# Norm chains of a transformer layer ordered tile by tile, with shifts on VectorE and another projection order

## The diff under test

Middle: the statistics of the attention output, the residual and its statistics are done for tile 0 and then for tile 1, and not for both tiles step by step. The shifts are made on VectorE, which waits for the root first. Tile 1 is normalised one half on VectorE, one half on ScalarE. GpSimd's update of `x1` comes after both tiles are normalised. The last projections of tile 0 come before three of tile 1. End: VectorE makes the shift of each tile as soon as its root is there, and the peak after that of tile 0; GpSimd makes both roots before its addition; SyncE reads the peak and branches before it waits for the stores.

```diff
@@ -55,8 +55,8 @@
 STACK = (16 * (PASSES + 1), 16 * PASSES)
 
 FIRST_NORM = TT
-SECOND_NORM = FIRST_NORM + SLOTS
-OUT_NORM = SECOND_NORM + SLOTS
+SECOND_NORM = FIRST_NORM + 1
+OUT_NORM = FIRST_NORM + 2 * SLOTS
 STATS = 4
 KB = 1024
 
@@ -374,16 +374,18 @@
             sp.dma_start(w_max_row[:], w_max_p[:]).then_inc(w_row_ready, 16)
             for t in range(SLOTS):
                 store_out(0, t)
-            for t in range(SLOTS):
-                sp.wait_ge(out_stored[t], 16 * OH)
             sp.wait_ge(w_peak_ready, 1)
             with sp.If(sp.value_load(w_peak[0:1, 0:1].bitcast(I32), min_val=0) > EXACT_BITS):
+                for t in range(SLOTS):
+                    sp.wait_ge(out_stored[t], 16 * OH)
                 for j in range(IT):
                     load_hidden(1, j)
                 for t in range(SLOTS):
                     store_out(1, t)
                 for t in range(SLOTS):
                     sp.wait_ge(out_stored[t], 2 * 16 * OH)
+            for t in range(SLOTS):
+                sp.wait_ge(out_stored[t], 16 * OH)
 
 
         @block.tensor
@@ -492,7 +494,10 @@
                 ahead[O_FIRST + k] = early[len(early) * k // steps:len(early) * (k + 1) // steps]
             ahead[HEADS] = [(1, 1, c) for c in range(WO_EARLY)]
             ahead[LAST - 1] = [(t, n, GROUPS - 2) for t, n in ((0, 0), (0, 1), (1, 0))]
-            ahead[LAST - 1] += [(1, 1, c) for c in range(WO_EARLY, GROUPS - 1)]
+            ahead[LAST - 1] += [(1, 1, c) for c in range(WO_EARLY, WO_EARLY + 2)]
+            ahead[LAST - 1] += [(0, n, KC - 1) for n in range(OH)]
+            ahead[LAST - 1] += [(1, 1, c) for c in range(WO_EARLY + 2, GROUPS - 1)]
+            ahead[LAST - 1] += [(1, n, KC - 1) for n in range(OH)]
 
             def fill(m, part):
 
@@ -574,12 +579,6 @@
                                              res[t][:, c * P:(c + 1) * P], ident[:])
                     if c % 4 == 3:
                         tr.then_inc(y_tr, 1)
-
-
-            for t in range(SLOTS):
-                for n in range(OH):
-                    project_out(t, n, KC - 1)
-
 
 
             for _ in range(KEEP_WARM):
@@ -799,14 +798,20 @@
                     gu_high(0, j, w)
                 wd_high(0, j)
 
+            def normalized(t, n):
+                at, norm = slice(n * N, (n + 1) * N), (SECOND_NORM + SLOTS * t) % STATS
+                nc.scalar.activation(res[t][:, at], x1[t][:, at], ACT.Identity, bias=shift[:, 1, t:t + 1],
+                                     scale=rstd[:, norm:norm + 1]).then_inc(y_ready[t], 1)
+
             act.wait_ge(res_added, OH)
             act.wait_ge(y_shift_ready, 1)
             for n in range(OH):
-                at = slice(n * N, (n + 1) * N)
-                nc.scalar.activation(res[0][:, at], x1[0][:, at], ACT.Identity, bias=shift[:, 1, 0:1],
-                                     scale=rstd[:, SECOND_NORM % STATS:SECOND_NORM % STATS + 1]).then_inc(y_ready[0], 1)
-            for t in range(SLOTS):
-                y_high(t)
+                normalized(0, n)
+            y_high(0)
+            act.wait_ge(res_added, SLOTS * OH)
+            act.wait_ge(y_shift_ready, 2)
+            normalized(1, 1)
+            y_high(1)
             for j in range(EARLY, GU_RING - 1):
                 for w in range(2):
                     gu_high(0, j, w)
@@ -843,6 +848,12 @@
                 nc.vector.tensor_scalar(var_eps[:, n:n + 1], mean_var[:, n, 1:2], EPS, None, ALU.add).then_inc(var_ready, 1)
                 norms[0] += 1
                 return norms[0] - 1
+
+            def shift_of(norm, k, t):
+
+                n = norm % STATS
+                dve.wait_ge(rstd_ready, norm + 1)
+                return nc.vector.tensor_scalar(shift[:, k, t:t + 1], mean_var[:, n, 0:1], rstd[:, n:n + 1], -1.0, ALU.mult, ALU.mult)
 
             def halves_of(tile):
                 return [tile[:, n * N:(n + 1) * N] for n in range(OH)]
@@ -1009,10 +1020,20 @@
                     scale_add(x1[t][:, at], o_bank[t][n][:], norm, res[t][:, at]).then_inc(res_added, 1)
                 return statistics(halves_of(x1[t]), [(res_added, OH * t + n + 1) for n in range(OH)])
 
-            first = [attention_norm(t) for t in range(SLOTS)]
-            second = [residual(t, first[t]) for t in range(SLOTS)]
-
-            normalize(res[1], x1[1], second[1], y_ready[1])
+            first, second = [], []
+            for t in range(SLOTS):
+                first.append(attention_norm(t))
+                second.append(residual(t, first[t]))
+                if t == 0:
+                    shift_of(second[t], 1, t).then_inc(y_shift_ready, 1)
+
+            dve.wait_ge(rstd_ready, second[1] + 1)
+            n = second[1] % STATS
+            nc.vector.tensor_scalar(res[1][:, 0:N], x1[1][:, 0:N], mean_var[:, n, 0:1], rstd[:, n:n + 1],
+                                    ALU.subtract, ALU.mult).then_inc(y_ready[1], 1)
+            shift_of(second[1], 1, 1).then_inc(y_shift_ready, 1)
+            for t in range(SLOTS):
+                shift_of(first[t], 0, t).then_inc(x1_shift_ready, 1)
             for t in range(SLOTS):
                 low_rows(y_banks[t], yt_hi, yt_lo, t, yt_hi_ready, yt_lo_ready)
             for j in range(EARLY):
@@ -1055,6 +1076,11 @@
                             dve.wait_ge(down_done, (run + 1) * IT)
                         nc.vector.tensor_tensor(res[t][:, at], o_bank[t][h][:], sd_row[:, at], ALU.mult).then_inc(ffn_out, 1)
                     norm = statistics(halves_of(res[t]), [(ffn_out, SLOTS * OH * run + OH * t + h + 1) for h in range(OH)])
+                    shift_of(norm, 2, t).then_inc(out_shift_ready, 1)
+                    if run == 0 and t == 0:
+
+                        dve.wait_ge(w_row_ready, 16)
+                        nc.vector.tensor_reduce(w_peak[:], w_max_row[:], AX.X, ALU.max).then_inc(w_peak_ready, 1)
                 def add_residual(t, h):
                     at = slice(h * N, (h + 1) * N)
                     nc.vector.tensor_tensor(res[t][:, at], res[t][:, at], x1[t][:, at], ALU.add).then_inc(out_ready[t], 1)
@@ -1079,8 +1105,6 @@
             nc.vector.tensor_reduce(w_max_p[:], w_max[:], AX.X, ALU.max).then_inc(w_max_ready, 1)
             dve.wait_ge(sd_loaded, 16)
             finish(0)
-            dve.wait_ge(w_row_ready, 16)
-            nc.vector.tensor_reduce(w_peak[:], w_max_row[:], AX.X, ALU.max).then_inc(w_peak_ready, 1)
             dve.wait_ge(w_peak_ready, 1)
             with dve.If(dve.value_load(w_peak[0:1, 0:1].bitcast(I32), min_val=0) > EXACT_BITS):
                 for j in range(GU_RING - 1):
@@ -1101,21 +1125,11 @@
                     nc.gpsimd.tensor_tensor(rstd[:, n:n + 1], var_eps[:, n:n + 1], neg_half[:], ALU.pow).then_inc(rstd_ready, 1)
                     norms[0] += 1
 
-            def shift_of(norm, k, t):
-
-                n = norm % STATS
-                pool.wait_ge(rstd_ready, norm + 1)
-                return nc.gpsimd.tensor_scalar(shift[:, k, t:t + 1], mean_var[:, n, 0:1], rstd[:, n:n + 1], -1.0, ALU.mult, ALU.mult)
-
             def finish(run):
-                for t in range(SLOTS):
-                    inverse_roots(1)
-                    shift_of(OUT_NORM + SLOTS * run + t, 2, t).then_inc(out_shift_ready, 1)
-                    if t == 0:
-
-                        pool.wait_ge(x1_ready, 1)
-                        pool.wait_ge(out_scaled, (OH + 1) * run + 1)
-                        nc.gpsimd.tensor_tensor(res[0][:, 0:N], res[0][:, 0:N], x1[0][:, 0:N], ALU.add).then_inc(out_ready[0], 1)
+
+                inverse_roots(SLOTS)
+                pool.wait_ge(out_scaled, (OH + 1) * run + 1)
+                nc.gpsimd.tensor_tensor(res[0][:, 0:N], res[0][:, 0:N], x1[0][:, 0:N], ALU.add).then_inc(out_ready[0], 1)
 
             def low_wv(k):
                 pool.wait_ge(wv_hi_ready, k + 1)
@@ -1188,15 +1202,14 @@
                     nc.gpsimd.tensor_scalar(bo_hi[:], bo_row[:], 1.0, 1.0, ALU.mult, ALU.mult).then_inc(bo_hi_ready, 1)
                     pool.wait_ge(bo_hi_ready, 1)
                     nc.gpsimd.tensor_tensor(bo_lo[:], bo_row[:], bo_hi[:].bitcast(F32), ALU.subtract).then_inc(bo_lo_ready, 1)
-            inverse_roots(SLOTS + 1)
-            shift_of(SECOND_NORM, 1, 0).then_inc(y_shift_ready, 1)
-            inverse_roots(1)
+            inverse_roots(2 * SLOTS)
+            pool.wait_ge(x1_shift_ready, SLOTS)
             for t in range(SLOTS):
 
-                shift_of(FIRST_NORM + t, 0, t).then_inc(x1_shift_ready, 1)
-                pool.wait_ge(x1_shift_ready, t + 1)
                 pool.wait_ge(y_ready[t], OH)
+            for t in range(SLOTS):
                 nc.gpsimd.tensor_scalar(x1[t][:], x1[t][:], shift[:, 0, t:t + 1], 1.0, ALU.add, ALU.mult).then_inc(x1_ready, 1)
+            pool.wait_ge(x1_ready, SLOTS)
             finish(0)
             pool.wait_ge(w_peak_ready, 1)
             with pool.If(pool.value_load(w_peak[0:1, 0:1].bitcast(I32), min_val=0) > EXACT_BITS):
```

## The program it belongs to

```
x = x + layernorm(attention(layernorm(x)))      # 32 heads of 32, ALiBi, causal, output projection + bias
x = x + layernorm(ffn(layernorm(x)))
ffn(y) = (silu(y @ w_gate.T * s_gate) * (y @ w_up.T * s_up)) @ w_down.T * s_down    # 2752 hidden, int32 weights
layernorm(x) = (x - mean) / sqrt(var + 1e-5)
```

## Baseline

| engine | busy us | share of the span |
|---|---|---|
| TensorE (PE) | 351.5 | 89% |
| TensorE weight load (PEld) | 307.3 | 78% |
| VectorE (DVE) | 257.7 | 65% |
| ScalarE (ACT) | 208.0 | 53% |
| GpSimd (POOL) | 128.0 | 32% |

### Profiler output for the unedited kernel

How to read it: one execution, slowest core, us unless ns; L and a number is a source line. 1 busy time by engine, 2 the same in 40 slices (tenths; PEclk the granted TensorE clock), 3 DMA queues, 4 the chain that set the end, 5 groups by cost and what they waited for, 6 DMA issues and landing times.

```text
span 395.5 us, 6128 instructions; the slowest of 8 cores (383.9 to 395.5 us)
## 1 busy us (share of the span) xinstructions
PE 351.5 (89%) x2148; PEld 307.3 (78%) x2148; DVE 257.7 (65%) x473; ACT 208.0 (53%) x359; POOL 128.0 (32%) x111
## 2 busy tenths in 40 slices
PE   1699979499999999897699979799999999999980
PEld 1488869388898889786577858599999999999950
DVE  4694026448557567868368767999977777777353
ACT  1532025436464566666377846468676567654311
POOL 0738647165455353558274700400000000000002
PEclk9999999889999999999699999989999999999995
DMA  6930775846426364776759050999999788610003
GB/s 171 353 121 2 191 190 206 228 133 186 123 63 193 102 165 147 204 206 194 240 158 304 29 161 0 283 319 338 342 340 348 287 302 291 232 32 2 1 0 110
DMA packets 27131, 72.15 MB, mean 182 GB/s; under 512 B 5477, under 2 KB 10741, under 8 KB 24406
## 3 DMA queue, kind: packets, MB, share of 16 engines
q1 hardware_dynamic: 27098, 71.73, 58.3%
HBM read 64.38 MB, written 7.42 MB: 182 GB/s over the span
## 4 chain that ended last, share of the span: by engine, by line
PE 64%; DVE 10%; DMA 8%; issue 8%; ACT 4%; POOL 3%; SPq 1%; DVEq 0%; ACTq 0%; POOLq 0%
PE bank L608 22%; PE bank L630 10%; PE bank L433 10%; PE bank L409 9%; PE bank L555 5%; DMA w_raw<-in_w_qk 3%; PE bank L534 3%; DVE probs L955 3%; PE bank L479 2%; DMA wv_raw<-in_w_v 2%; ACT pt_hi L722 2%; PE bank L526 2%; DVE bn L840 2%; DMA qk_dram<-qk_parts 1%; DMA k_stack<-qk_dram 1%
## 5 line engine op out<-in xcount | busy, mean ns | idle before, releaser
L977 DVE TENSOR_TENSOR pt_lo<-bank,pt_hi 128x256 fp32r<-128x256 f32 x64 | 35.6, 558 | 39.5 <-ACT pt_hi L722 38.3
L1101 POOL TENSOR_TENSOR rstd<-var_eps,neg_half 128x1 f32<-128x1 f32 x10 | 5.5, 549 | 158.5 <-DVE var_eps L843 158.5
L715 ACT ACTIVATE probs<-probs,neg_max 128x256 f32<-128x256 f32 x64 | 38.1, 613 | 28.3 <-DVE neg_max L955 26.4
L921 DVE TENSOR_REDUCE w_max<-gu_raw 128x1 f32<-128x1024 int32 (+1 forms) x44 | 51.9, 1184 | 0.0
L608 PE MATMUL bank<-yt_hi,gu_hi 128*128 128x256 f32 (+1 forms) x352 | 50.1, 286 | 0.7 <-ACT yt_hi L751 0.7
L608 PE MATMUL bank<-yt_lo,gu_hi 128*128 128x256 f32 (+1 forms) x352 | 50.1, 286 | 0.0
L608 PEld LDWEIGHTS bank<-yt_hi,gu_hi 128*128 128x128 f32 (+1 forms) x352 | 47.1, 192 | 2.5 <-ACT yt_hi L751 0.9
L955 DVE CUSTOM_DVE_ANT_0 probs<-bank,mask 128x256 f32<-128x256 f32 x64 | 33.1, 551 | 23.3 <-PE bank L526 22.1
L608 PEld LDWEIGHTS bank<-yt_lo,gu_hi 128*128 128x128 f32 (+1 forms) x352 | 46.0, 193 | 0.0
L739 ACT ACTIVATE gu_hi<-gu_raw 128x1024 fp32r<-128x1024 int32 (+1 forms) x44 | 44.9, 1029 | 0.0
L1130 POOL TENSOR_TENSOR w_lo<-w_raw,w_hi 128x1024 fp32r<-128x1024 f32 x16 | 39.3, 2457 | 1.3
(11 more groups left out here) (96 smaller groups left out, 720.7 us busy)
## 6 DMA issues: line engine op xcount, KB each, us to landing
gu_raw<-in_w_gu SPq DMA_DIRECT2D x21, 1024.0 KB, 9.9
wd_raw<-in_w_down SPq DMA_DIRECT2D x21, 512.0 KB, 11.0
w_raw<-in_w_qk SPq DMA_DIRECT2D x16, 512.0 KB, 6.5
k_stack<-qk_dram SPq DMA_DIRECT2D x24, 256.0 KB, 5.6
wv_raw<-in_w_v SPq DMA_DIRECT2D x8, 512.0 KB, 8.7
qk_dram<-qk_parts SPq DMA_DIRECT2D x16, 256.0 KB, 2.6
wo_raw<-in_w_out SPq DMA_DIRECT2D x8, 512.0 KB, 7.7
q_stack<-qk_dram SPq DMA_DIRECT2D x24, 128.0 KB
```

What stands on the lines that cost most here:

```text
L715: nc.scalar.activation(pr, pr, ACT.Exp, bias=neg_max[:, m % 2, i:i + 1], scale=-1.0).then_inc(exp_done, 1)
L921: nc.vector.tensor_reduce(top, src, AX.XY if w < 2 else AX.X, ALU.max, apply_absolute_value=True).then_inc(seen, 1)
L977: nc.vector.tensor_tensor(pt_lo[n % 2][at], tr_bank[i][:, 0:WIDTH[i]].rearrange("p (j q) -> p j q", q=P), pt_hi[n % 2][at].bitcast(F32), A ...
```

## Expected

The bound was the chains over VectorE, GpSimd and ScalarE that TensorE waits for before the hidden layer and at the end. Middle +1.2, end net +0.8 and pause +0.2 gave +2.2 us: 397.4 us, range 395.0 to 399.2.

## On the chip

Change in run time: +0.56%.

The changed kernel took 397.19 us (median of 20 runs) against 395.0 us before (20 runs): ratio 1.0056, interval 1.0034 to 1.0077, so 1.3 to 3.0 us more. The profiled execution after has a span of 396.0 us on its slowest core, core 1.

A forecast was written before the change was run, and what follows sets the result against it.

The forecast's parts named there:

- the sum: Whole kernel: plus 1.2 us middle, plus 0.8 net at the end, plus 0.2 for the pause; total plus 2.2 us.
- The middle: Chain between output projection and hidden layer: VectorE's waits for each root outweigh its earlier start, plus 1.2 us.
- Tile 0's earlier readiness buys nothing: Middle: the first tile being ready earlier gains nothing, because the hidden layer waits for both tiles.
- The longer pause and the clock: Ahead of the hidden layer: a longer pause, after which the granted clock was 0.55, put down at 0.2 us.
- The end up to the last addition: End: VectorE's wait, shift and peak delay tile 1, then GpSimd's addition and four VectorE steps; plus 2.6 us.
- The branch: Very end: the branch on the peak leaves the path; 1.8 us credited of SyncE's 2.5 us wait for TensorE's queue.
- the part not credited: Very end: the rest of SyncE's 2.5 us wait beyond the credited 1.8, since VectorE still branches after its last addition.

## Review

### Why the prediction was right on the sum and wrong on one term

I had predicted 397.4 us; the kernel took 397.19 against 395.0 before. **The main cause** is that the change makes VectorE and GpSimd, which run their steps in program order, wait for results of each other where the old order gave them other work meanwhile. VectorE waits for GpSimd's roots with nothing in between, and at the end GpSimd's addition waits for a root it does not need. That makes the middle (from VectorE's last low part of the projection's operand to the first matmul of the hidden layer) 1.14 us longer and the way from the last down matmul to VectorE's last addition 2.49 us longer, and the longer pause of TensorE costs 0.89 us of clock in the hidden layer. The early peak (the largest weight is found sooner, so that the branches on it come sooner) takes 1.67 us off behind the last addition. All four are means over the eight cores of the two profiled executions, and they add to 2.85 us; the measured difference is 2.2 us (1.3 to 3.0). The proof is a kernel that differs from the changed one in the place of two steps alone: tile 1's statistics ahead of the wait for tile 0's second root, and GpSimd's addition between the two roots. Its middle takes 14.43 to 14.54 us instead of 15.31 to 15.69 (before 14.34), its way to the last addition 7.30 instead of 8.47 us (before 5.99), and as a whole 1.002 (0.999 to 1.0049) of the time before, against 1.0056 for the changed kernel.

Point by point:

- **The middle (predicted +1.2 us): right.** VectorE did start right after its last low part, 1.1 us sooner than before relative to it. Its way from there to the start of the fourth root (the last inverse root ahead of the hidden layer) took 11.76 us instead of 10.56, because three steps on this way now each wait about 0.66 us for a root, 2.0 us together, against the 1.1 us won. The divided normalisation gave back 0.24 us (3.79 us from the fourth root to the first hidden matmul before, 3.55 after); it was not run alone. On four cores the sum is +0.97 us; on the others it is up to 1.35, with the transposes partly at the lower clock.
- **Tile 0's earlier readiness buys nothing: right on the time, but it does matter.** Its transposes came between the reader-less matmuls and the wait for tile 1, which leaves TensorE idle for 2.68 us in one piece. And the parts of the change hang together: with VectorE's old order put back under the new shifts, the fourth root came 1.5 us sooner, but ScalarE got tile 0 too late and the middle took 15.37 to 16.31 us.
- **The longer pause and the clock (predicted +0.2 us): the step that failed.** I saw the granted clock of 0.55 from 256.5 to 260 and took its cost as nearly fixed. It was +0.89 us on the mean core, since five of eight cores needed 128.2 to 128.6 us for the hidden layer, where none had needed more than 127.39. With the pause filled by 11 matmuls that nobody reads, all eight cores took 125.90 or 125.91 us and the clock was 1.00 in every window of that stretch. So this term was undersized by about 0.7 us, and the kernel before had paid 1.1 us of the same kind already. Some 0.17 us of the middle's 1.14 is this clock as well (15.48 us on the mean core, 15.31 with the pause filled). The size is rough, because chance moves it: with the old middle the mean was 127.00 us in one profiled execution and 126.33 in another, with the new middle 127.89 and 127.57. Of the 16 cores of the first two none was above 127.39, and of the 16 of the last two none below 127.14. The Trainium skill, "TensorE: Matmul & The Clock Gate", section "What's actually happening", says that the throttled state is the default and that activity releases it, with 1.2 GHz idle and 2.4 GHz busy; the trace agrees, with 0.50 of full speed (1.2 GHz) behind the pause and 1.00 (2.4 GHz) with it filled.
- **The end up to the last addition (predicted +2.6 us): right,** with 2.49 us. Of these, 1.17 us came back when GpSimd's addition was moved ahead of the second root. The other 1.3 us are, as the trace reads and as no run isolates, mostly VectorE's wait for the first root, the shift and the peak ahead of tile 1's scaling, which starts 1.14 us behind the last down matmul instead of 0.01. The peak alone in that place, in the old kernel, cost nothing (5.98 to 5.99 us).
- **The branch (predicted -1.8 us): right in size, -1.67 us, with the wrong reason for the part not credited.** SyncE's last wait for TensorE's queue fell from 2.5 to 0.2 us. With the early peak alone in the old kernel the way from the last addition to the end fell by about 0.9 us, and the whole kernel took 0.9949 (0.9907 to 0.999) of its time. I had kept 0.7 us back because VectorE still branches after its last addition. The trace says otherwise: VectorE's branch takes 0.07 us and is over at 391.7, before its last addition ends at 392.16. What held the end before was TensorE's branch, 3.96 us on the slowest core (3.4 to 4.1 on the eight), which could start only when the peak was there; it ended 0.3 to 0.4 us ahead of the end of the span on every core. After the change it takes 3.3 to 3.8 us and is over 6 us or more before the end, and what holds the end is the last store: SyncE waits for it until 395.5 of 396.0 us. That the size fitted so well is luck; the 0.8 us by which the changed kernel gained more than the old one did by the early peak alone were not isolated. The Trainium skill, "Runtime: NRT & Kernel Launch", section "Instruction fetch mechanics", says that a taken branch to a target outside the fetched pages has to fetch it first. The traces are in keeping with it and do not prove it: during TensorE's branch the queues for instructions moved three packets before and two after, and nothing in them says for which engine.

The four stages add to 2.85 us, 0.65 more than I had added up, nearly all of it the clock. The measured difference, 2.2 us, has an interval of 1.3 to 3.0 that holds both; that it equals my sum to a tenth is luck.

One thing stays open in part. The kernel with the middle's change alone took 1.010 (1.0051 to 1.0149) and the one with VectorE's old order 1.011 (1.0068 to 1.0152) of the time before, 4.0 and 4.4 us by these ratios on 395.95, while their stages add to about 2 us each on the mean core. The spans of all eight cores, averaged over all executions that count in the ratio and not only the profiled one, are 2.7 us (2.2 to 3.1) and 2.9 us (1.8 to 4.0) above those of the kernel before it was timed with. So 0.7 to 0.9 us of what the stages leave out is in the mean core: the one profiled execution of before may have had a longer hidden layer than most (127.00 us, and 126.33 in another profile of the same middle), which is not shown. The other 1.3 to 1.5 us is in how much later than the mean the slowest core is. In most profiles that is the core that comes out of the attention phase last, and five or six executions do not settle how often it gets the low clock as well. Likewise the times of the halves, 4.0 us (2.0 to 5.9) for the middle alone and 1.9 us (0.4 to 3.4) for the end alone, add to more than the 2.2 us (1.3 to 3.0) of both, though the intervals leave room for it.

### What to carry to other kernels

When a chain hops between engines that run in program order, draw each engine's queue and ask what it does during each hop; taking one tile through the whole chain first exposes every hop (here 0.66 us each), while work of the other tile placed in the hop hides it (one filled hop gave back 1.0 us of the middle here). Moving a small step to another engine to save a hop also moves it behind that engine's queue, so step and order have to be chosen together. Look at the pauses of TensorE between its last warm-up work and the next long stretch, and fill the longest: here 11 matmuls that nobody reads, in one pause, were worth about 2 us of hidden layer on the mean core, though the whole time did not show it clearly. A branch on a value costs each engine its own time, so look at every engine's: here the one on TensorE was some 50 times as long as VectorE's, and what helped was to have its value while TensorE was already idle.

### What the runs showed of the hardware that was not expected

- The hidden layer, with the same instructions, took a small set of durations on the cores compared here: 125.9 to 126.0 us with the clock at 1.00 throughout, 127.1 to 127.4 on other cores, with the old middle as with the new, and 128.1 to 128.6 on some cores with the new middle, or with VectorE's old order put back into it, and on none with the old middle. Which of them a core gets differs between cores of one execution: 125.97 and 127.39 both occur before, 127.14 and 128.56 both after.
- Six cores of the kernel with VectorE's old order took 125.9 us too, though their middle was at least as long as after. On three of them the clock was 1.00 in the middle as well, which took 15.4 us. On the other three the low clock fell ahead of the hidden layer (a mean of 0.87 from the first reader-less matmul to the first hidden one), so that its cost was in the middle (16.05 to 16.24 us). The two cores with 128.4 us had both, a mean of 0.83 there and a middle of 16.3 us.
- The branch on the same value took 3.3 to 5.3 us on TensorE in all eight kernels, on every core, and 0.07 us or less on each of the other engines. When its value came last, TensorE's branch ended 0.3 to 0.4 us ahead of the end of the span on every core; having the value sooner took 0.9 us off behind the last addition in the old kernel, and 1.67 us in the changed one.
